# Thin attention stages with group programs of their own, shifted by half a group; beginning, store and deep layers changed too

**Profiler page.** How to read it: one execution, slowest core, us unless ns; L and a number is a source line. 1 busy time by engine, 2 the same in 40 slices (tenths; PEclk the granted TensorE clock), 3 DMA queues, 4 the chain that set the end, 5 groups by cost and what they waited for, 6 DMA issues and landing times.

```text
span 2845.7 us, 95474 instructions
## 1 busy us (share of the span) xinstructions
PE 2719.3 (96%) x33408; PEld 2529.7 (89%) x33408; DVE 2192.1 (77%) x5302; ACT 2138.0 (75%) x8462; POOL 1341.3 (47%) x1480
## 2 busy tenths in 40 slices
PE   6999998788889999999999999999999999999998
PEld 5999997677779999999999989999989999999998
DVE  6777776676677787868887878787878778888776
ACT  4888777666667788868888858887678788688885
POOL 3545465543444545465445445445344444454342
PEclk9999998887789999999999999999999999999999
DMA  4000000001010010000000000000000000000000
GB/s 114 0 4 3 0 2 12 0 1 38 0 27 13 0 31 1 19 9 9 22 9 1 20 17 0 23 9 19 9 10 22 9 1 19 17 1 1 2 0 16
DMA packets 39464, 36.37 MB, mean 13 GB/s; under 512 B 13008, under 2 KB 33744, under 8 KB 39088
## 3 DMA queue, kind: packets, MB, share of 16 engines
q1 hardware_dynamic: 39216, 33.14, 4.4%
HBM read 32.09 MB, written 1.05 MB: 12 GB/s over the span
## 4 chain that ended last, share of the span: by engine, by line
PE 85%; issue 6%; POOL 3%; DVE 3%; ACT 2%; DMA 1%; SPq 0%; DVEq 0%; POOLq 0%; ACTq 0%
PE score_ps L1073 13%; PE pT_both L1098 13%; PE pT_both L1044 9%; PE pT_both L1088 8%; PE pT_both L1046 8%; PE pT_both L1045 8%; PE pT_both L1112 6%; PE score_ps L1112 6%; PE pT_both L1333 3%; PE score_ps L1044 3%; PE score_ps L1045 3%; PE score_ps L1046 3%; POOL probs L452 2%; ACT probs L563 2%; PE pT_both L1040 1%
## 5 line engine op out<-in xcount | busy, mean ns | idle before, releaser
L452 POOL TENSOR_TENSOR probs<-probs,rinv 128x480 f32<-128x480 f32 (+1 forms) x896 | 895.3, 1016 | 1133.4 <-DVE rinv L790 1125.2
L563 ACT ACTIVATE probs<-score_ps,negmax 128x128 f32<-128x128 f32 (+1 forms) x3584 | 1243.0, 399 | 116.4 <-DVE negmax L785 110.6
L563 ACT ACTIVATION_READ_ACCUMULATOR probs<-score_ps,negmax 128x1 f32 x3584 | 871.6, 243 | 0.0
L785 DVE TENSOR_REDUCE negmax<-score_ps 128x4 f32<-128x480 f32 (+1 forms) x896 | 541.8, 666 | 249.2 <-PE score_ps L1073 248.8
L573 ACT ACTIVATE pT<-pT_both 128x1024 f32<-128x1024 f32 (+1 forms) x448 | 438.8, 1021 | 280.5 <-PE pT_both L1088 271.0
L1073 PE MATMUL score_ps<-qkT 64*128 64x120 f32 (+3 forms) x7168 | 468.2, 289 | 2.0 <-ACT qkT L550 1.6
L1073 PEld LDWEIGHTS score_ps<-qkT 64*128 64x128 f32 (+1 forms) x7168 | 433.7, 199 | 8.7 <-issue 4.5
L1098 PE MATMUL pT_both<-pT,v_sb 120*64 120x128 f32 (+3 forms) x7168 | 430.7, 288 | 2.1 <-ACT pT L573 2.1
L1098 PEld LDWEIGHTS pT_both<-pT,v_sb 120*64 120x64 f32 (+3 forms) x7168 | 368.6, 138 | 34.2 <-issue 4.6
L795 DVE TENSOR_SCALAR qkT<-pT_both 128x512 f32<-128x512 f32 (+1 forms) x526 | 352.4, 675 | 19.4 <-PE pT_both L1046 16.9
L1088 PE MATMUL pT_both<-ident,probs 64*120 64x64 f32 (+1 forms) x7168 | 280.9, 227 | 70.2 <-POOL probs L452 53.0
(11 more groups left out here) (79 smaller groups left out, 4864.5 us busy)
## 6 DMA issues: line engine op xcount, KB each, us to landing
w_raw<-L_xattn_w_qkv SPq DMA_DIRECT2D x12, 512.0 KB, 4.6
w_raw<-L_xattn_w_kv SPq DMA_DIRECT2D x8, 384.0 KB, 5.5
wo_sb<-L_xattn_w_sa_o SPq DMA_DIRECT2D x8, 256.0 KB
w_raw<-L_xattn_w_q SPq DMA_DIRECT2D x4, 512.0 KB, 3.8
wo_sb<-L_xattn_w_ca_o SPq DMA_DIRECT2D x8, 256.0 KB
obias<-out_biases SPq DMA_DIRECT2D x1, 1408.0 KB, 12.5
w_raw<-L_xattn_Wq SPq DMA_DIRECT2D x2, 512.0 KB, 4.3
wo_sb<-L_xattn_Wo SPq DMA_DIRECT2D x4, 256.0 KB
```

What stands on the lines that cost most here:

```text
L452: nc.gpsimd.tensor_tensor(p, p, r, ALU.mult).then_inc(probs_ready, 1)
L563: e = nc.scalar.activation(probs[:, q % 4, h, 0:keys], score_ps[q % 4][:, h, 0:keys], ACT.Exp, bias=negmax[:, q % 4, h:h + 1], accum_out=s ...
L785: nc.vector.tensor_reduce(negmax[:, q % 4, :], score_ps[q % 4][:, :, 0:keys], AX.X, ALU.max, negate=True).then_inc(negmax_ready, 1)
```

**Old kernel.**

| | before |
|---|---|
| median of three executions | 2846.5 us |
| profiled execution, its own time | 2847.46 us |
| span of its profile | 2845.7 us |
| granted TensorE clock, mean | 0.968 |
| TensorE busy | 2719.3 us (96%) |
| VectorE busy | 2192.1 us (77%) |
| ScalarE busy | 2138.0 us (75%) |
| GpSimd busy | 1341.3 us (47%) |

**Task.**

```python
def attention(xq, xkv, wq, wk, wv, wo, bo):
    q, k, v = heads(xq @ wq), heads(xkv @ wk), heads(xkv @ wv)
    attn = softmax(einsum('bhid,bhjd->bhij', q, k) * d_head ** -0.5)
    return merge(einsum('bhij,bhjd->bhid', attn, v)) @ wo + bo

def feed_forward(x, w1, b1, w2, b2):           # hidden width 512
    return gelu(x @ w1 + b1) @ w2 + b2         # gated: a * gelu(gate)

# every stage: x = stage(layernorm(x)) + x
```

**Patch.** Thin attentions no longer use the common program of a group. On VectorE, ScalarE and TensorE they get `thin_group` and `last_thin_group`. The shift: scores and the transposes of the first pair of quads belong to the turn before, transposes and copies stand between exponentials, and chunks of queries and keys go to other PSUM banks. The loop over deep layers is written out in Python. At the start the halves of the query and key matrices are loaded and split apart, GpSimd splits the value matrix, and the statistics of the other sequences are spread over the first group. The store goes out in four parts.

```diff
     run_list(FRONT, deep_layer(0)[0])
-    with eng.Fori(0, DEPTH3 - 1) as layer:
+    for layer in range(DEPTH3 - 1):
         run_list(deep_layer(layer), deep_layer(layer + 1)[0])
...
-            if a.thin:
-                return (free_ps[0], free_ps[1], av_ps[0], flat(score_ps[0]))[c]
...
+        def thin_qk_bank(c):
+            return (av_ps[0], free_ps[0], free_ps[1], flat(score_ps[0]))[c]
...
+            def load_first(a):
+                q, k, v, wo = attn_w[a.number]
+                for lo, done in ((0, first_w_loaded), (512, w_loaded)):
+                    for n, w in enumerate((q, k)):
+                        sp.dma_start(w_raw[:, n, lo:lo + 512], w[:, lo:lo + 512]).then_inc(done, 16)
+                sp.dma_start(w_raw[:, 2, :], v).then_inc(w_loaded, 16)
+                return wo, SLOT
...
-            sp.wait_ge(y_taken, B * STAGES + 1)
-            sp.dma_start(out.rearrange("b s d -> s b d"), xs[:, :, :]).then_inc(stored, 16)
-            sp.wait_ge(stored, 16)
+            tokens_out = out.rearrange("b s d -> s b d")
+            parts = ((0, 4 * GB), (4 * GB, 6 * GB), (6 * GB, 7 * GB), (7 * GB, B))
+            for lo, hi in parts:
+                sp.wait_ge(y_taken, B * (STAGES - 1) + hi + 1)
+                sp.dma_start(tokens_out[:, lo:hi, :], xs[:, lo:hi, :]).then_inc(stored, 16)
+            sp.wait_ge(stored, 16 * len(parts))
...
             inverse_deviation(0, 0)
+            pool.wait_ge(w_loaded, 16 * QKV_DMAS)
+            for part in range(FIRST_V_PARTS):
+                cols = slice(part * 512, part * 512 + 512)
+                nc.gpsimd.tensor_copy(w_hi[:, 0, 2, cols], w_raw[:, 2, cols]).then_inc(first_v_hi, 1)
+                pool.wait_ge(first_v_hi, part + 1)
+                nc.gpsimd.tensor_tensor(w_lo[:, 0, 2, cols], w_raw[:, 2, cols], w_hi[:, 0, 2, cols], ALU.subtract)\
+                    .then_inc(w_split, 1)
             pool.wait_ge(params_loaded, 48)
...
+                def thin_group(g):
+                    Q = a.number * 64 + g * QUADS
+                    evacuate_pT(Q, 0, a.keys)
+                    exponentials(Q + 4, 4, a.keys)
+                    evacuate_pT(Q + 2, 2, a.keys)
+                    exponentials(Q + 5, 5, a.keys)
+                    exponentials(Q + 6, 6, a.keys)
+                    evacuate_qk(a, g + 1, 3, thin_qk_bank(3))
+                    exponentials(Q + 7, 7, a.keys)
+                    evacuate_pT(Q + 4, 4, a.keys)
+                    exponentials(Q + 8, 8, a.keys)
+                    evacuate_pT(Q + 6, 6, a.keys)
+                    exponentials(Q + 9, 9, a.keys)
+                    evacuate_v(a, a.number * 32 + (g + 1) * 4 + 2, 2, free_ps[1])
+                    exponentials(Q + 10, 10, a.keys)
+                    exponentials(Q + 11, 11, a.keys)
...
+            def split_first(matrix, half):
+                n = half * 2 + matrix
                 cols = slice(half * 512, half * 512 + 512)
-
-                def part(t):
-                    return t.rearrange("p a n -> p (a n)")
-
-                raw = part(w_raw[:, bass.ds(matrix, 1), cols])
-                hi = part(w_hi[:, a.slot, bass.ds(matrix, 1), cols])
-                lo = part(w_lo[:, a.slot, bass.ds(matrix, 1), cols])
-                nc.vector.tensor_copy(hi, raw).then_inc(w_hi_ready, 1)
+                nc.vector.tensor_copy(w_hi[:, 0, matrix, cols], w_raw[:, matrix, cols]).then_inc(w_hi_ready, 1)
                 dve.wait_ge(w_hi_ready, n + 1)
-                nc.vector.tensor_tensor(lo, raw, hi, ALU.subtract).then_inc(w_split, 1)
+                nc.vector.tensor_tensor(w_lo[:, 0, matrix, cols], w_raw[:, matrix, cols], w_hi[:, 0, matrix, cols],
+                                        ALU.subtract).then_inc(w_split, 1)
...
+                if between is not None:
+                    between((2, 3))
                 qk(4)
+                if between is not None:
+                    between((4,))
...
-                    between()
+                    between((5, 6, 7))
...
+                def thin_group(g, par, pair, last_pair):
+                    Q = a.number * 64 + g * QUADS
+                    n = a.number * 32 + g * PAIRS
+                    two_ahead = ahead(a.stage, g, last_pair, pair, nxt)
+                    st, ga, pa, _ = two_ahead
+                    def update(i, bank):
+                        dve.wait_ge(xbias_ready, a.stage * NG + g + 1)
+                        add_y(a.stage, g * GB + i, 1, bank)
+                    def stats(i):
+                        stats_of_new(a.stage, g * GB + i, 1)
+                        moments_of_new(a.stage, g * GB + i, 1, i == 1)
+                    def qk(c):
+                        evacuate_qk(a, g + 1, c, thin_qk_bank(c))
+                    evacuate_out(a, n, 0)
+                    row_max(Q + 6, 6, a.keys)
+                    row_max(Q + 7, 7, a.keys)
+                    inverse_sum(Q + 4, 4)
+                    qk(0)
+                    evacuate_out(a, n + 1, 1)
+                    qk(1)
+                    inverse_sum(Q + 5, 5)
+                    qk(2)
+                    inverse_sum(Q + 6, 6)
+                    if a.cross and not last_pair:
+                        split_context(ga, par)
+                        context_rest(ga, par, a.turn * NG + ga)
+                    normalise_rows(st, ga, pa)
+                    if last_pair:
+                        split_w1(nxt)
+                    inverse_sum(Q + 7, 7)
+                    row_max(Q + 8, 8, a.keys)
+                    row_max(Q + 9, 9, a.keys)
+                    evacuate_out(a, n + 2, 2)
+                    row_max(Q + 10, 10, a.keys)
+                    row_max(Q + 11, 11, a.keys)
+                    inverse_sum(Q + 8, 8)
+                    evacuate_out(a, n + 3, 3)
+                    evacuate_v(a, a.number * 32 + (g + 1) * 4, 0, free_ps[0])
+                    inverse_sum(Q + 9, 9)
+                    shape_hT(st, ga, av_ps[0])
+                    split_hT(st, ga, par)
+                    inverse_sum(Q + 10, 10)
+                    row_max(Q + 12, 12, a.keys)
+                    row_max(Q + 13, 13, a.keys)
+                    update(0, free_ps[0])
+                    inverse_sum(Q + 11, 11)
+                    update(1, free_ps[1])
+                    stats(0)
+                    stats(1)
...
-            for part in range(W_PARTS):
-                split_part(first, part // 2, part % 2)
+            dve.wait_ge(first_w_loaded, 32)
+            split_first(0, 0)
             normalise_rows(0, 0, 0)
+            split_first(1, 0)
             take_hT(0, 0, 0)
+            dve.wait_ge(w_loaded, 16 * QKV_DMAS)
+            split_first(0, 1)
+            split_first(1, 1)
             normalise_rows(0, 1, 0)
-
-            def statistics_of_rest():
-
-                dve.wait_ge(x_loaded, 16)
-                for b in range(2 * GB, B, GB):
-                    statistics(b, b, GB).then_inc(stats_ready, 1)
+            dve.wait_ge(x_loaded, 16)
+            def statistics_of_rest(groups):
+                for g in groups:
+                    statistics(g * GB, g * GB, GB).then_inc(stats_ready, 1)
             take_first_group(first, between=statistics_of_rest)
...
-                pe.wait_ge(w_split, (a.number + 1) * W_PARTS)
+                if f is not None:
+                    pe.wait_ge(w_split, (a.number + 1) * W_PARTS)
...
+                    if f is None:
+                        pe.wait_ge(w_split, W_PARTS)
                     project_v(a, 0, 0, av_ps[1])
                     act_done(7)
...
+                def thin_group(g, par, last_pair):
+                    Q = a.number * 64 + g * QUADS
+                    n = a.number * 32 + g * PAIRS
+                    y_before = a.stage * B + g * GB
+                    v_after = a.number * 32 + (g + 1) * 4
+                    act_before, dve_before = a.qk_by_act(g + 1), a.qk_by_dve(g + 1)
+                    def qk(c):
+                        chunk_of_qk(a, 1 - par, c, thin_qk_bank(c))
+                    pe.wait_ge(exp_ready, Q + 4)
+                    scores(a, 3)
+                    weigh_values(a, n, 0)
+                    pe.wait_ge(y_taken, y_before + 1)
+                    transpose_probs(Q + 2, 2, a.keys)
+                    pe.wait_ge(hT_ready, a.stage * NG + g + 2)
+                    pe.wait_ge(outT_ready, n + 2)
+                    qk(0)
+                    weigh_values(a, n + 1, 2)
+                    qk(1)
+                    qk(2)
+                    pe.wait_ge(exp_ready, Q + 5)
+                    qk(3)
+                    pe.wait_ge(outT_ready, n + 3)
+                    pe.wait_ge(dve_qk_ready, dve_before + a.qk_count(0))
+                    transpose_probs(Q + 4, 4, a.keys)
+                    pe.wait_ge(dve_qk_ready, dve_before + DVE_QK)
+                    pe.wait_ge(act_qk_ready, act_before + ACT_QK)
+                    pe.wait_ge(exp_ready, Q + 6)
+                    scores(a, 0)
```

(140 more changed lines are left out.)

**Outcome.** New time over old: 0.9758, so faster.

| | before | after |
|---|---|---|
| median of four executions | 2846.43 us | 2774.47 us (2768.92 to 2782.68) |
| profiled execution | 2847.46 us | 2768.92 us |
| span of its profile | 2845.7 us | 2767.1 us |
| granted TensorE clock, mean | 0.968 | 0.993 |
| TensorE busy | 2719.3 us | 2678.1 us |

The ratio of after to before is 0.9758, with a 95% interval from 0.9735 to 0.9781: 72 us less between the medians, 78.6 us between the two profiled executions. The time after is spread over 14 us, and the executions with the lower time are those with the higher mean clock (0.993 against 0.987 and 0.990).

What follows compares the result with a forecast made beforehand. The prediction took the serial order of the thin stages to bind, with no engine full; 48 + 13 + 9 + 2.5 = 72 us less gives 2774 us, between 2738 and 2808 us.

Steps and rivals of the forecast that it cites:

- Thin groups: Thin stages: serial order binds; overlapping its waits takes a turn from 23.2 to 20 us, 48 us less over 16 turns.
- Layers: Two turns of the layer loop: written out code removes most of TensorE's idling and the low clock after it, 13 us less.
- the quarter that was to remain: Layer loop's turns: written out code should keep about a quarter of the cost of idling and low clock.
- Beginning: Kernel start: half matrices and fewer splits ahead of the first projection give 6 us, spreading the statistics some 3.
- Store: Kernel end, from the store's issue to the span's end: a last part of an eighth saves 2.5 us.
- The way to the other side: Thin stages: VectorE later, TensorE's clock low, 25 us a turn; code loading eats the gain at the layers; about 2865 us.

**Why the prediction was right, and where its reason was off.**

The forecast was 2774 us against a measured median of 2774.47. It was a sum of four terms, 72.5 us. That it came within 0.5 us is luck: the four executions after spread over 14 us. In the two profiled executions, from which the stretches below are read, the terms and the rest add up to 78.6 us. With the thin attentions alone put back on their old programs the kernel took 2815.0 us, which between medians gives 41 us to the thin programs and 32 us to the other three terms, where the forecast had 48 and 24.5.

**Thin groups, 48 us.** The forecast said that a group's serial order binds, that its waits would overlap, and that a group would go from 23.2 to 20 us. Measured: 50.5 us less in the two thin stages of the profiled executions, with groups of 19.5 and 20.6 us on average (136.4 and 144.5 us for seven). The size was right; the step that named the mechanism was only partly right. The forecast read that TensorE's work would be 15 to 16 us at full clock, but took the low clock for a detail beside the order. The main cause of the measured gain is that TensorE's clock came back. Before, the thin stages had some 149 us at half clock, after it 32; the same 4300 matmul records took 362.5 us of busy time before and 327.1 after, which is 35.4 of the 50.5 us, while idling fell by only 15.1. With the old thin programs and unread transposes put into three of their holes, nothing else changed, the kernel took 2790.2 us against 2815.0 without them: more work in the old order, and 25 us less (19 us by the ratios to the kernel before). The two thin stages were 34.6 us shorter in its profile, with some 130 us less at half clock. With two holes filled it took 2804.1 us. The share of the order itself is what remains: at full clock an old group with its holes filled took 20.2 (cross) to 20.8 us (self) and a new one mostly 18.9 to 19.4, which over 14 groups is at most 20 us. The shift therefore works twice: it shortens the chain a little, and it leaves TensorE less idling (23.5 us in seven groups of the thin self attention instead of 30.9), with which the clock mostly stays up. It is not that each hole got small: with the three holes filled a group ran wholly at full clock although TensorE still waited 2.2 us at one place in it, while the longest wait in the thin self attention before was 1.8 us. How the 50.5 us divide can be said within some 10 us, not closer, since the pieces at half clock fall differently in each execution.

This fits the Trainium skill, "TensorE: Matmul & The Clock Gate", section "What's actually happening": "the default state is throttled, and activity releases the throttle." This case's runs agree: with the old thin programs, unread transposes in the holes raised the mean granted clock of the two thin stages from 0.84 and 0.79 to 0.96 and 0.96. Before the change TensorE was busy for 176.6 of 213.8 us in the thin self attention and its feed forward, and its granted clock averaged 0.86 there.

**Layers, 13 us.** The forecast took the idling of 5.5 us and the low clock behind it from the trace, twice, less a quarter; 15 to 17 us less a quarter is 11.3 to 12.8 us, so that its 13 us was rounded up. Measured: 6.7 and 7.1 us, 13.8 in all. With the loop alone put back, the hole returned at the same place and cost 14.6 us. Mechanism and size were right; the quarter that was to remain nearly did not (TensorE waited 0.9 us behind the first turn).

**Beginning, 9 us.** Measured: 8.7 us, 4.3 to the first row maximum and 4.4 in the first attention. The split was forecast as 6 and 3. The first projection did move by 6.9 us (from 18.80 to 11.93), but VectorE reached the first row maximum 2.1 us after its scores had ended, as the statistics of three groups now stand ahead of it; before, it took it at once. The forecast counted the spreading of the statistics as a gain alone. Behind the first maximum TensorE idled again (3.36 and 4.44 us busy of 5 between 20 and 30 us) and its clock averaged 0.72 from 25 to 30 us; that cost less than 1 us, as in the kernels with the same beginning where the clock stayed at 1.00 there, the first attention took 158.2 us for seven groups instead of 159.0. Misses of 1.7 and 1.4 us nearly cancelled. The beginning was not put back by itself.

**Store, 2.5 us.** Measured 3.3: from the issue of the last part to the end 2.2 us, for an eighth of the data, where the whole took 5.5. The store was not put back by itself either.

Some 2.3 us more lie in stretches where the forecast saw nothing, 1.8 of them behind the last group of the wide cross attention ahead of the deep layers (66.8 us instead of 68.6). With the thin programs put back it was 68.9 us there although the layers stayed written out, so it is not the layers. The mean granted clock of this stretch was 0.98 before and with the thin programs put back, and 1.00 after, so the 1.8 us go with a short piece at half clock; why it went stays open.

The way to the other side, VectorE late in every group and a clock that stays low at 25 us a group, did not come about, nor did the longer code eat the gain at the layers. VectorE's wait for scores fell from 24.4 to 3.4 us in seven groups.

**What to carry to other kernels.**

Where several engines pass work round and none is full, as in the thin stages here, count TensorE's holes as twice a cost: their own length, and the half clock that they bring on the work around them. The test is cheap: put unread matmuls into the holes; if the kernel gets faster, the clock was the price, and reordering that closes the holes is worth more than the waits that it removes. A loop over a long body is worth writing out where the trace shows all engines standing behind its turn.

**What the runs showed that was not expected.**

- Work that nobody reads made the kernel with the old thin programs faster by 19 to 25 us (2815.0 to 2790.2 us between medians): eighteen transposes in each thin group but the last, 0.9 us at full clock at each of three places.
- The half clock came in runs of groups. With two of the holes filled, six groups of the cross attention in a row each had 10.2 us at half clock, and all but the first took 23.1 to 24.0 us, while three groups in a row of the self attention had none and took 20.8 us: some 3 us a group. That one piece at half clock brings on the next would explain it; no run tests that.
- The longest wait did not tell the clock. In the seven groups of the thin self attention before, TensorE's longest wait was 1.8 us and its clock averaged 0.82; with three holes filled a group with a wait of 2.2 us ran at 1.00.
- A turn of the layer loop stopped TensorE, VectorE and ScalarE together: in 5 us they were busy for 1.54, 0.17 and 0.08 us, and the granted clock averaged 0.67 in them and 0.64 in the 5 us behind.
